# Cross-attention and a top-2 mixture of experts on one core: list pages, prologue and drain rearranged, list loads issued from two engines

### What does this kernel compute?

```python
q = layernorm(x) @ Wq; k = ctx @ Wk; v = ctx @ Wv         # 16 heads of 16, 77 keys per batch
S = where(key < len, q k / sqrt(16), -1e20)
x = x + (softmax(S) @ v) @ Wo
u = layernorm(x)
s = softmax(u @ centroids.T + expert_biases)              # 16 experts
top-2 of s -> gates g
x = x + u + sum_over_top2 g_e * (u @ Wr[e] + br[e]) + (u @ (Ws0 + Ws1) + bs0 + bs1) / 2
```

### What was edited?

- Padding: `REACH` goes from 3 to 5, up to 4 paddings are in flight, the last is that of tile 11 (13 before), and each is issued at the start of the next GpSimd step. The semaphore of the fills is split: the scatter of tile 0 waits for two pages, that of tile 2 for the other three and the spare block. The pad block is set at GpSimd's very start and in pieces of four rows. Page numbers (formerly L758 to L760) move to the end of VectorE's step.
- Prologue: `wq` ahead of `ctx` and `lens` ahead of `const` in their queues; the wait for `rest` and `ebias` goes from before the first step to the end of step 0; statistics of tile 0 after the key block, those of tile 2 after the first subtraction; `value_block(1)` behind the second subtraction, `shared_weights` from step 0 to step 1; the value projection of batch 1 in two halves around the third transpose group; the third warm-up matmul halved.
- Drain: the centroids are multiplied by the centring matrix once (`centc`), x of the last tile is transposed as it stands, and its logits are scaled by rstd on VectorE; its u row leaves the path to its logits. VectorE takes shift of that tile over from GpSimd. Scatters of tiles 12 and 13 come ahead of `scale_second`; the routing of tile 14 has a bank of its own; TensorE's order changes.
- List loop: two lists are transposed ahead of the first product, the third behind it; ScalarE loads lists 1 and 3, SyncE the other 45.

```diff
-REACH = 3
+REACH = 5
+INFLIGHT = 4
@@ names and helpers
+        lastT = uTl[NU - 1]
+        centc = sb("centc", [P, DC, EXPERTS])
+        spare = S[:, BANKS - 1, 0:D].rearrange("p (c n) -> p c n", c=DC)
...
+            return S[:, BANKS - 2, 0:EXPERTS] if t == TILES - 2 else O[:, 0:EXPERTS]
...
         def flipped(k):
-            return k + 1
+            return k + 1 if k < AHEAD else max(k, AHEAD + 1)
         def multiplied(k):
-            return AHEAD + k + 1
+            return AHEAD + k
+            if k == RUN:
+                eng.wait_ge(uT_psum, TILES)
@@ sync
-            sp.wait_ge(pool_set, 3)
-            sp.dma_start(lists[DUMMY:DUMMY + P, :], padblock[:, 0, :]).then_inc(filled, 16)
+            sp.wait_ge(pool_set, 2)
...
-                             padblock[:, :, :].rearrange("p r w -> p (r w)")).then_inc(filled, 16)
+                             padblock[:, :, :].rearrange("p r w -> p (r w)")).then_inc(filled[int(page_of >= 2)], 16)
+            sp.dma_start(lists[DUMMY:DUMMY + P, :], padblock[:, 0, :]).then_inc(filled[1], 16)
             load_x(sp, 3)
...
-                    list_load(sp, k, four[k - g])
+                    if k not in (1, 3):
+                        list_load(sp, k, four[k - g])
@@ scalar
+                if s == TILES:
+                    act.wait_ge(centc_psum, 1)
+                    nc.scalar.activation(centc[:, :, :], idle_bank[:, 0:DC * EXPERTS].rearrange("p (c e) -> p c e", c=DC),
+                                         ACT.Copy).then_inc(centc_ready, 1)
+                    act.wait_ge(uT_psum, t + 1)
+                    nc.scalar.activation(uT[t][:, :, :], u_bank(t), ACT.Copy).then_inc(uT_ready, 1)
+                    row(t, 1).then_inc(row1_ready, 1)
...
+                if s == TILES:
+                    act.wait_ge(lastT_psum, 1)
+                    nc.scalar.activation(lastT[:, :, :], spare, ACT.Copy).then_inc(lastT_ready, 1)
...
+            act.wait_ge(table_ready, 1)
+            two = [first_row(mybir.EngineType.Activation, k) for k in (1, 3)]
+            lists_whole(act)
+            list_load(act, 1, two[0])
+            list_load(act, 3, two[1])
@@ gpsimd
+            for j in range(0, RUN, 4):
+                nc.gpsimd.memset(padblock[:, j:j + 4, 0:D], 0.0)
+            nc.gpsimd.memset(padblock[:, :, D:ROW].bitcast(i32), PADROW).then_inc(pool_set, 1)
             pool.wait_ge(arrived["const"], 16)
...
                 if t == 0:
-                    pool.wait_ge(filled, 16 * (1 + REACH))
+                    pool.wait_ge(filled[0], 16 * 2)
+                if t == 2:
+                    pool.wait_ge(filled[1], 16 * (REACH - 2 + 1))
                 if t >= REACH:
-                    pool.wait_ge(padded[(t - REACH) % 2], 16 * ((t - REACH) // 2 + 1))
+                    pool.wait_ge(padded[(t - REACH) % INFLIGHT], 16 * ((t - REACH) // INFLIGHT + 1))
...
             for s in range(TILES + 3):
-                if s == TILES:
+                if 1 <= s - 4 <= TILES - REACH:
+                    pad_page(s - 4)
+                if TILES - 1 <= s <= TILES:
                     scatter_rows(s - 3, s)
                 if is_tile(s - 1):
                     scale_second(s - 1)
-                if is_tile(s - 3) and s != TILES:
+                if is_tile(s - 3) and not TILES - 1 <= s <= TILES:
                     scatter_rows(s - 3, s)
-                if 1 <= s - 3 <= TILES - REACH:
-                    pad_page(s - 3)
@@ vector
             def take_logits(t):
                 dve.wait_ge(r_psum, t + 1)
-                V.tensor_tensor(logits[:, t, :], O[:, 0:EXPERTS], ebias[:, :], ALU.add).then_inc(r_taken, 1)
+                if t == TILES - 1:
+                    dve.wait_ge(rstds_ready, t + 1)
+                    V.scalar_tensor_tensor(out=logits[:, t, :], in0=O[:, 0:EXPERTS], scalar=rstds[:, t, 0:1], in1=ebias[:, :],
+                                           op0=ALU.mult, op1=ALU.add).then_inc(r_taken, 1)
...
-            dve.wait_ge(arrived["rest"], 16)
-            dve.wait_ge(arrived["ebias"], 16)
...
-                    if opens:
-                        dve.wait_ge(reached_ready, t)
-                        link(V.tensor_scalar(page[:, t:t + 1], reached[:, :], EIGHTS, EIGHTS, ALU.add, ALU.subtract))
...
+                if s == TILES:
+                    take_logits(s - 2)
+                    choose(s - 2)
...
+                t = s - 3
+                if 1 <= t <= TILES - REACH:
+                    dve.wait_ge(reached_ready, t)
+                    link(V.tensor_scalar(page[:, t:t + 1], reached[:, :], EIGHTS, EIGHTS, ALU.add, ALU.subtract))
...
                 if s == 0:
+                    value_block(1)
+                    dve.wait_ge(arrived["rest"], 16)
+                    dve.wait_ge(arrived["ebias"], 16)
+                if s == 1:
                     shared_weights()
@@ tensor, drain
+            pe.wait_ge(uT_ready, t)
+            for c in range(DC):
+                last = M(route_bank(t - 1), uT[t - 1][:, c, :], cent[:, c, :], start=(c == 0), stop=(c == DC - 1))
+            last.then_inc(r_psum, 1)
             pe.wait_ge(oT_ready, t + 1)
             pe.wait_ge(out_taken, t)
...
             last.then_inc(out_psum, 1)
-            route(t - 1)
-            shared(0, (1,))
+            pe.wait_ge(wsr_ready, 1)
+            rank(t - 1)
+            pe.wait_ge(out_taken, TILES)
+            for c in range(DC):
+                last = transpose(spare[:, c, :], x[:, t, c * P:(c + 1) * P])
+            last.then_inc(lastT_psum, 1)
+            shared(0)
+            pe.wait_ge(lastT_ready, 1)
+            for c in range(DC):
+                last = M(route_bank(t), lastT[:, c, :], centc[:, c, :], start=(c == 0), stop=(c == DC - 1))
+            last.then_inc(r_psum, 1)
             shared(1)
-            rank(t - 1)
-            shared(2, (0,))
-            transpose_u(t)
-            shared(2, (1,))
-            route(t)
-            shared(3)
+            shared(2)
             rank(t)
...
+            shared(3)
+            transpose_u(t)
             for n in range(4, HANDOVER):
                 shared(n)
...
-            for k in range(AHEAD):
+            for k in range(AHEAD - 1):
                 list_transposes(k).then_inc(list_stepped, 1)
```

More of the change, by code:

```diff
@@ L467, in _ @@
                 t = s - 2
-                if is_tile(t):
+                if s == TILES + 1:
+                    row(t, 1).then_inc(row1_ready, 1)
+                if is_tile(t) and s != TILES:
                     act.wait_ge(uT_psum, t + 1)
@@ L772, in _ @@
                 t = s - 2
-                if is_tile(t) and not TILES - 2 <= s < TILES:
+                if is_tile(t) and not TILES - 2 <= s <= TILES:
                     take_logits(t)
@@ L847, in _ @@
             pe.wait_ge(warm_set, 1)
-            for _ in range(3):
-                M(T[:, :, :].rearrange("p a n -> p (a n)"), warm[:, 0:P], warm[:, :], start=True, stop=True)
+            for n in (512, 512, 256):
+                M(T[:, :, :].rearrange("p a n -> p (a n)")[:, 0:n], warm[:, 0:P], warm[:, 0:n], start=True, stop=True)
             pe.wait_ge(center_ready, 1)
@@ L1013, in _ @@
                     queries(n)
+                elif s == TILES - 1:
+                    for to in range(DC):
+                        for c in range(DC):
+                            last = M(idle_bank[:, to * EXPERTS:(to + 1) * EXPERTS], center[:, int(c != to), :], cent[:, c, :],
+                                     start=(c == 0), stop=(c == DC - 1))
+                    last.then_inc(centc_psum, 1)
                 else:
@@ L1053, in _ @@
             pe.wait_ge(o_ready, TILES)
+            pe.wait_ge(centc_ready, 1)
             for c in range(DC):
```

114 lines of the change are left out of this document (58 added, 56 removed).

### What did one profiled run look like?

The page is one execution under the profiler, slowest core; times in us unless marked ns, Lnnn a source line. Parts: engine busy times, 40 slices in busy tenths (PEclk is TensorE's granted clock), DMA queues, the critical chain, the costliest instruction groups (busy, mean ns, idle before and its releaser), DMA issues.

```text
span 262.7 us, 5125 instructions
## 1 busy us (share of the span) xinstructions
PE 220.6 (84%) x1543; PEld 185.1 (70%) x1543; DVE 161.0 (61%) x508; ACT 96.0 (37%) x241; POOL 136.9 (52%) x235
## 2 busy tenths in 40 slices
PE   7958999999889998889899697798959798846394
PEld 3837888798878888779888476586737686625283
DVE  2799678888878889888885556176613242230261
ACT  3113566655546556555444220223213232210022
POOL 1440221435645556545586742088888888885000
PEclk9999999999889999999999979799997999999689
DMA  5989999999511022112121321567677511200996
GB/s 168 368 242 218 288 309 326 406 429 412 224 44 41 20 83 85 63 46 75 60 103 60 122 83 49 156 196 233 200 207 218 166 67 37 92 15 3 364 383 208
DMA packets 20314, 45.12 MB, mean 172 GB/s; under 512 B 5283, under 2 KB 13989, under 8 KB 19112
## 3 DMA queue, kind: packets, MB, share of 16 engines
q1 hardware_dynamic: 12624, 27.76, 33.2%
q0 software_dynamic: 5664, 13.03, 13.4%
q10 hardware_dynamic: 2000, 4.01, 4.3%
HBM read 23.22 MB, written 46.29 MB: 265 GB/s over the span
## 4 chain that ended last, share of the span: by engine, by line
PE 66%; DMA 10%; DVE 7%; issue 7%; POOL 4%; SPq 2%; ACT 1%; POOLq 0%; DVEq 0%; ACTq 0%
PE O L923 12%; PE B L882 6%; PE T L845 6%; PE T L1101 5%; PE B L1101 5%; PE S L845 5%; PE S L894 4%; PE A L1101 4%; PE B L996 4%; PE O L1101 4%; PE A L845 3%; DMA lists<-padblock,run_i 3%; DMA ebias<-in_ebias 2%; DVE rowmax L691 2%; DMA wr<-y 2%
## 5 line engine op out<-in xcount | busy, mean ns | idle before, releaser
L547 POOL DMA_INDIRECT lists<-urow,pos x32 | 32.8, 1026 | 41.2 <-PE S L894 31.2
L494 ACT ACTIVATE uTl<-S 128x256 f32<-128x256 f32 x47 | 17.7, 384 | 59.5 <-PE S L845 50.0
L422 ACT ACTIVATE pT<-T 128x512 f32<-128x512 f32 (+1 forms) x48 | 25.3, 526 | 28.3 <-PE T L845 26.3
L923 PEld LDWEIGHTS O<-vfront,pT 128*128 128x128 f32 x256 | 29.9, 192 | 0.3 <-DVE logits L714 0.3
L923 PE MATMUL O<-vfront,pT 128*128 128x34 f32 x256 | 30.1, 273 | 0.0
L845 PE MATMUL T<-const,s_sb 128*128 128x128 f32 (+1 forms) x160 | 25.9, 276 | 3.9 <-DVE s_sb L706 3.1
L691 DVE TENSOR_REDUCE rowmax<-S 128x16 f32<-128x1232 f32 x16 | 23.1, 1442 | 9.3 <-PE S L894 8.1
L448 ACT ACTIVATE urow<-x,shift,rstds 128x256 f32<-128x256 f32 x32 | 19.0, 595 | 13.8 <-POOL shift L561 13.5
L845 PEld LDWEIGHTS T<-const,s_sb 128*128 128x128 f32 (+1 forms) x160 | 19.6, 141 | 6.3 <-issue 4.5
L882 PE MATMUL B<-xT,wqc 128*128 128x128 f32 x128 | 18.3, 286 | 6.5 <-issue 5.0
L590 POOL DMA_INDIRECT y<-yrow,padblock x16 | 15.6, 976 | 12.6 <-DVE yrow L823 10.0
(11 more groups left out here) (203 smaller groups left out, 469.8 us busy)
## 6 DMA issues: line engine op xcount, KB each, us to landing
lists<-padblock SPq DMA_DIRECT2D x3, 2056.0 KB, 19.7
padblock<-lists SPq DMA_DIRECT2D x32, 128.5 KB
wr<-in_wrT SPq DMA_DIRECT2D x1, 4096.0 KB
br<-in_br SPq DMA_DIRECT2D x1, 2048.0 KB
wr<-y SPq DMA_DIRECT2D x4, 512.0 KB, 8.4
wr<-y ACTq DMA_DIRECT2D x4, 512.0 KB, 8.7
urow<-lists SPq DMA_DIRECT2D x15, 128.5 KB
x<-in_x SPq DMA_DIRECT2D x1, 1024.0 KB, 27.7
```

Of the source, the lines that this page charges most:

```text
L422: nc.scalar.activation(pT[t % 2][0:rows, c0:c1, :], T[0:rows, 0:c1 - c0, :], ACT.Exp).then_inc(p_ready, 1)
L494: nc.scalar.activation(uTl[k % NU][:, :, :], flips[k % 4][:, 0:D].rearrange("p (c n) -> p c n", c=DC), ACT.Copy).then_inc(lT_ready, 1)
L547: nc.gpsimd.indirect_dma_start(out=lists, out_offset=bass.IndirectOffsetOnAxis(ap=pos[:, t, c:c + 1], axis=0), in_=urow[t % NR][c][:, :], ...
L923: last = M(to, pT[t % 2][0:v.shape[0], c, :], v.rearrange("p h j -> p (h j)"), start=(c == 0), stop=(c == CH - 1), skip_group_check=True)
```

### What were the times without the change?

| | |
|---|---|
| median of three runs | 264.41 us (262.88 to 266.91) |
| profiled execution, own time | 264.64 us |
| its span, first to last instruction | 262.7 us |
| mean granted TensorE clock | 0.96 |
| busy TensorE / weight loads / VectorE / ScalarE / GpSimd | 220.6 / 185.1 / 161.0 / 96.0 / 136.9 us |
| moved by DMA | 45.12 MB, 172 GB/s in the mean |

### What was expected?

TensorE sets the tile loop's pace, not alone; GpSimd bounds the list loop. From 264.64 us, +0.3 after the stall, -5.0 later steps, -0.3 filler and -6.2 drain give 253.4, rounded to 253.5; range 248.5 to 260.5.

### Did it help?

Change in run time: -3.7%.

| | before | after |
|---|---|---|
| median of 4 runs each, us | 264.46 (262.88 to 266.91) | 254.44 (252.78 to 254.96) |
| ratio, 95% interval | | 0.9629 (0.956 to 0.970) |
| profiled execution, us | 264.64 | 254.96 |
| its span, us | 262.7 | 253.1 |
| mean granted clock of TensorE | 0.96 | 0.959 |

The changed kernel is 3.7% faster. 253.5 us had been predicted.

The account below looks back on a forecast made before the run.

Parts of the forecast that it names:

- Prologue, 2.5 us predicted: Prologue: row maximum 0.9, multiply 1.9, half value projection 0.5, less 0.8 for `shared_weights`: net 2.5 us gained.
- some 0.2 less because `lens` and `wq` come first: Prologue, row maximum: some 0.2 us earlier because these two loads go first; part of the 0.9 us taken.
- Page numbers, 0.55 a step: Tile loop: moved off the queries' path, they save 0.55 us a step (0 to 0.64), 6.0 in 11 steps.
- Rival C: Tile loop: VectorE becomes the bound, 0.43 us of slack for 0.6 needed; nine steps give nothing, 258.4 us; chance 0.13.
- The two pages, stall of 5.6 us: Tile loop: two more fills cost 14.5 us, x of tiles 8 to 15 lands at 61.0, ScalarE stalls 5.6.
- 1.7 taken, with 6.1 as the bound: Landing of x: time taken back because SyncE can issue the fills 6 us earlier; 1.7 us (0 to 6.1).
- the case A: The whole sum, with x landing between 58 and 65 us: 250.5 to 257.5 us; chance 0.46.
- rival B: No stall at x of tiles 8 to 15: fills at 6 us a page, x before 55.5, 249.6 us; chance 0.2.
- the third thing the prediction named as its risk: Tile loop, last of three listed ways to fail: TensorE's clock falls behind the stall; no size given.
- Drain, 6.5 us: Drain: first result scatter at 164.5 instead of 170.69, 6.2 us (3.5 to 7), and 0.3 for the smaller filler.
- rival D: Drain gives 3 us instead of 6.2, as the clock drops or TensorE's block ends after 161.5: 256.6 us; chance 0.14.
- The first page of GpSimd: Tile loop: issued at about 57, ahead of x's landing, it may make x up to 3 us later.

Follow-up runs that it names:

- the repeat: The kernel after run again unchanged, in a later group of runs: 255.30 us, ratio 0.971 to the kernel before.
- the kernel with fillers: The kernel after plus five unused matmuls on TensorE, two in step 15 and three ahead of the transposes of u of tile 14: 253.20 us, ratio 0.960.
- the eight pages: The kernel after with REACH = 8 instead of 5, so three more pages are filled: 274.24 us, ratio 1.041.
- The kernel with three pages: The kernel after with REACH = 3 instead of 5, all else the same: 254.16 us, ratio 0.958.
- with four: The kernel after with REACH = 4 instead of 5: 252.67 us, ratio 0.961.
- the combination: Kernel after with REACH = 4, `const` first, earlier x loads and unused matmuls; tile 14's power before tile 12's scatter 250.48 us, or behind it 250.77.
- the power first: The kernel after with GpSimd's power of tile 14 ahead of the scatter of tile 12, as before: 253.02 us, ratio 0.954.
- x ahead: The kernel after with x and xT of tiles 8 to 15 issued behind the third fill instead of all five: 256.17 us, ratio 0.975.

### Why was the prediction right, and where it was not?

**Prologue, 2.5 us predicted.** At the reciprocal of step 3 the repeat is 2.3 us ahead of before, the kernel with fillers 2.5, the profiled kernel after 0.7. The difference is the first product, which takes 1.99 us in the first two and 3.60 in the last. So the sum was right in an execution with the short first product, but two terms of it were not. The row maximum gained nothing (12.60 against 12.48; 0.9 predicted). The step that failed is "some 0.2 less because `lens` and `wq` come first". The load that moved back, `const`, was used at 3.48 before and at 6.3 to 6.7 now in most runs. VectorE, which wants both loads, starts at 6.46 in the repeat and started at 5.62 before, and TensorE's product went from 6.40 to 7.12. The multiply was right (2.17 to 0.23). The Trainium skill (SBUF — State Buffer, section Who interferes with whom) says that VectorE and GpSimd share a pair of ports, which VectorE takes in some modes of an operation such as this tensor_scalar, and that whoever comes second waits for the other's whole instruction; the trace agrees: the multiply of 2.17 us ends at 16.13 and the memset beside it at 16.02, and without the memset it takes 0.23 us, in all thirteen profiles of the changed prologue. The half of the value projection gave 0.74 (from the first transposes, 15.85 in the repeat and 17.66 before, to the next reciprocal, 7.35 and 8.09 us), 0.5 predicted. `shared_weights` made the next step longer by 0.80, as predicted (7.07 to 7.87 us), but the step behind it was 0.54 shorter (7.54 to 7.00): the backlog is worked off again, which had not been counted.

**Page numbers, 0.55 a step.** Measured 0.57, shown by the run with the block moved back. There are ten such steps and not eleven: the one from step 14 to 15 took 7.53 us before already. That is 5.7 instead of 6.0. Rival C, VectorE as the bound, is out: the reciprocal follows without any idle time of VectorE and the step is still 7.42.

**The two pages, stall of 5.6 us.** The mechanism is shown by the eight pages, and the price of a page lies at 7.0 us in the mean of five (5.9 to 8.7 by single pairs). What was mis-sized is what the earlier issue gives back: 1.7 taken, with 6.1 as the bound. The kernel with three pages shows it directly: the same three fills, only issued earlier, and x is there at 43.9 instead of 48.2, so 4.3 us are given back. With two pages more x is there at 57.0 in the repeat, 13.1 us later, and at 61.4 with fillers, 17.5 later, where 14.5 was taken. So the case A of the prediction and rival B both occur, from one execution to the next, and the profiled one had B here. What makes the difference of 4 to 6 us in the landing is open. A wait up to 1.3 us costs nothing, one of 5.8 costs 4.8. There the clock was at half too (0.62 in 62 to 64 us, 0.53 in 64 to 66), which is the third thing the prediction named as its risk.

**What was missing: the scatters of tiles 4 and 5.** Steps 8 and 9 cost 1.3 us (profiled) and 1.8 (repeat) because ScalarE can't rewrite a row before its scatter has landed. The windows show what is likely in the way: in 72 to 74 us the DMA engines moved 376 GB/s in the kernel after, and 6 before. The loads of `wr` and `br` are behind the pages in SyncE's queue and so end later: the traffic falls below 200 GB/s at 66 us with three pages in the changed kernel (126 in 66 to 68), at 70 before and at 76 after. The prediction had followed x behind the pages, and not what stands behind x. With three pages the wait is gone, with four it is 0.35 us, which supports this; with the combination it was there once (2.60 us) and once not, though the traffic had ebbed earlier in both, so the backlog is the likely cause and not a shown one.

**Before had its own loss.** From step 6 to 8 the kernel before took 17.56 us where two plain steps are 15.98: its granted clock was 0.73 and 0.50 in 70 to 74 us. Ahead of it TensorE had waited (1.58 of 2 us busy in 66 to 68), but the 0.63 us ahead of the queries stand in every step with page numbers, so why it fell in this one is open. The 1.6 us were in its time, and the profiled new kernel has no such piece there. The prediction had not separated them from the steps. They make up for the scatter waits in the account: 5.7 + 1.6 - 1.3 is 6.0, and 5.9 was measured.

**Drain, 6.5 us.** Right in its mechanism and, with the whole clock, near its size (6.2). In the kernel after it gave 4.0, which is rival D in its size and in that the clock dropped. The step of the sum that failed is the full clock that it took for granted in this stage. The cause that D gives, "The delay of tile 14 by 1.8 us drops the clock", is not borne out: the clock fell at 136.84, before the idle time of 1.29 us that the late row brought, and it fell with the power first as well. With fillers in both places it stayed at 1.00. That TensorE's block would be the new limit was right: the first list transpose follows the shared expert directly, and from it to the first result scatter it is 3.7 us (3.9 to 4.1 predicted).

**List loop and end.** 46 distances as said, but at 1.53 us instead of 1.50 (160.19 to 230.67), so 1.4 us longer, while the end behind it was 0.6 shorter. Over all executions here the 47 scatters took 69.1 to 72.2 us, and before had the shortest one. A scatter's issue of 0.97 to 1.00 us and a memset of 0.34 to 0.35 make most of it. All thirteen profiles with changes lie above the one of before (69.2 the lowest), the memsets at 0.34 to 0.35 us in place of 0.33. With one profile of before, whether that is spread or an effect of the change is open.

**ScalarE's list loads.** 0, as predicted and measured. The Trainium skill (DMA: Bandwidth & Descriptors, section Issuing engines are not separate DMA queues) says that issuing from several engines saves only the sequencer's time. The two 9.52 us do not speak against it and do not test it, since TensorE was busy elsewhere in both.

**The first page of GpSimd.** By the rule of the Trainium skill that the prediction cites (DMA: Bandwidth & Descriptors, section Queues, rings and completion order) x would have been at 64 us and the time 256.5. With five pages in this order x came by 57.24 in all profiled executions but one, each time before GpSimd's first page was issued. In the one with 61.4 that page was issued at 57.29, 4.1 us ahead. At what share it was served isn't told apart by these runs, so they neither show the rule nor speak against it.

**The sum.** Without a stall the prediction had 15.0 us (rival B). Of that the profiled execution is missing 1.8 in the prologue, 0.3 for the eleventh step, 2.5 in the drain, 1.3 of scatter waits and 0.8 from the first result scatter on, and has 1.6 more for the clock that before had lost: 9.9, and 9.7 were measured. The prediction took 3.8 off for a stall that didn't come here. So the total is right partly by luck: errors of 5.1 us took the place of one of 3.8.

### What carries over to other kernels?

A load that is put ahead of others in a queue moves all of them: follow each one behind it to the instruction that waits for it, the last as well as the next. Where the work of a stage is rearranged, look at the clock that TensorE is granted in it; five matmuls of no use brought the drain from 28.5 to 31.0 us down to 27.6 to 27.9 here, more than the order of GpSimd did. A term that a profile shows in every step (0.6 us of idle time ahead of the queries) is a far safer forecast than one that hangs on when a transfer lands, and an unchanged repeat of the kernel tells how far one trace can be trusted for the latter.

### What did the runs show of the hardware?

- The first product of the prologue takes 1.99 to 2.01 us in ten of the thirteen profiles with the changed prologue and 3.6 to 3.7 in three (the kernel after, eight pages, x ahead), and its weight loads 337 ns instead of 190, while the windows give a granted clock of 1.00 from 5 to 15 us (an expectation above calls it half clock, which the windows do not show). It costs the start 1.6 us. The idle time ahead of it does not tell the cases apart: 1.16 us with 3.60, and 1.60 us with 1.99 in the kernel with fillers. The cause is open.
- Two small loads in one queue: the second is there at about 6 us, whichever it is. `const` as the first was used at 3.48 us in the kernel before, as the second at 6.3 to 6.7 in most profiles (5.4 in one); `lens` as the second was used at 5.62 and 6.02.
- A fill of one page (2056 KB, from the pad block to the lists) (2.105 MB) costs what stands behind it 7.0 us in the mean of five, by the landings of x with three and with eight pages, so 300 GB/s; single pairs give 5.9 to 8.7 us.
- In the drain of the unchanged kernel after TensorE was granted half clock for 10.2 us in one execution and for 6.8 in the other. The clock fell while the engine was at work (136.84 in the kernel after, which worked to 137.09).
